# Residual sum, early weight loads and attention's start rearranged in a transformer layer on eight cores

**Profile.** The page is one execution under the profiler, slowest core; times in us unless marked ns, Lnnn a source line. Parts: engine busy times, 40 slices in busy tenths (PEclk is TensorE's granted clock), DMA queues, the critical chain, the costliest instruction groups (busy, mean ns, idle before and its releaser), DMA issues.

```text
span 3248.4 us, 47153 instructions; the slowest of 8 cores (3216.9 to 3248.4 us)
## 1 busy us (share of the span) xinstructions
PE 3127.9 (96%) x15800; PEld 1434.3 (44%) x15800; DVE 2073.2 (64%) x2690; ACT 1024.7 (32%) x1855; POOL 226.3 (7%) x429
## 2 busy tenths in 40 slices
PE   5989999999999999999999999999999999999999
PEld 2434444444444444444444444444444444444444
DVE  4334188867775777767887777667777113477773
ACT  2544333432332233233443323222333000244420
POOL 0001000010100011100001000000000000000000
PEclk8999999999999999999999999999999999999999
DMA  8966766678877577876667776767666765677454
GB/s 229 229 134 154 161 128 130 116 144 151 170 152 203 170 144 148 156 164 130 119 123 145 160 155 136 174 198 151 139 146 129 271 226 162 150 186 194 113 142 138
DMA packets 253001, 517.13 MB, mean 159 GB/s; under 512 B 37968, under 2 KB 156128, under 8 KB 243808
## 3 DMA queue, kind: packets, MB, share of 16 engines
q0 software_dynamic: 61200, 235.43, 40.7%
q1 hardware_dynamic: 188912, 268.21, 28.0%
q10 hardware_dynamic: 2656, 10.49, 1.0%
HBM read 606.03 MB, written 121.40 MB: 224 GB/s over the span
## 4 chain that ended last, share of the span: by engine, by line
PE 77%; DMA 9%; DVE 7%; issue 4%; ACT 2%; SPq 0%; DVEq 0%; ACTq 0%; POOLq 0%
PE p_f L754 40%; PE p_f L730 11%; PE p_gm L622 7%; PE p_f L964 6%; DMA s_hatt<-x_in 2%; PE p_f L849 2%; PE p_o L808 2%; PE p_f L908 1%; DMA d_o<-s_hatt 1%; PE p_sr L849 1%; DVE s_acc L1129 1%; DMA d_g<-s_gs 1%; PE p_o L908 1%; PE p_o L849 1%; DMA s_slab<-wm_in 1%
## 5 line engine op out<-in xcount | busy, mean ns | idle before, releaser
L754 PE MATMUL p_f<-s_F,s_slab 128*128 128x512 bf16 x4784 | 1057.3, 380 | 6.1 <-DVE s_slab L1230 5.6
L754 PEld LDWEIGHTS p_f<-s_F,s_slab 128*128 128x128 bf16 x4784 | 460.4, 98 | 551.8 <-issue 11.4
L754 PE MATMUL p_f<-s_F,s_blk 128*128 128x512 bf16 x2384 | 540.6, 383 | 6.7 <-DVE s_F L1191 3.4
L622 PE MATMUL p_gm<-s_wm,s_xa 128*128 128x512 bf16 x1408 | 314.9, 386 | 40.3 <-ACT s_kv L1569 28.3
L754 PEld LDWEIGHTS p_f<-s_F,s_blk 128*128 128x128 bf16 x2384 | 230.2, 98 | 277.2 <-issue 18.7
L730 PE MATMUL p_f<-s_blk,s_slab 128*128 128x512 bf16 x944 | 224.6, 383 | 10.9 <-DVE s_stA L1201 7.5
L622 PEld LDWEIGHTS p_gm<-s_wm,s_xa 128*128 128x128 bf16 x1408 | 138.8, 99 | 215.6 <-issue 56.1
L964 PE MATMUL p_f<-s_R,s_slab 128*128 128x512 bf16 x1024 | 222.9, 380 | 2.3 <-DMA s_R<-d_hid 2.3
L1669 ACT ACTIVATE s_stA<-s_tm,s_cst 128x512 bf16<-128x512 f32 x188 | 134.4, 720 | 275.0 <-DVE s_tm L1280 186.1
L1129 DVE TENSOR_REDUCE s_acc<-s_prod 128x256 f32<-128x1792 f32 x64 | 207.2, 3238 | 0.0
L1263 DVE TENSOR_TENSOR s_tm<-p_f,s_tm 128x512 f32<-128x512 f32 x64 | 44.2, 691 | 205.3 <-PE p_f L754 195.7
(11 more groups left out here) (225 smaller groups left out, 3691.9 us busy)
## 6 DMA issues: line engine op xcount, KB each, us to landing
s_slab<-h_in POOLq DMA_DIRECT2D x156, 512.0 KB, 6.5
s_ksp<-d_kv SPq DMA_DIRECT2D x192, 256.0 KB, 6.2
s_blk<-h_in POOLq DMA_DIRECT2D x76, 512.0 KB, 7.5
s_slab<-w_in POOLq DMA_DIRECT2D x54, 512.0 KB, 6.0
s_F<-d_frm SPq DMA_DIRECT2D x10, 1920.0 KB, 18.5
d_hid<-s_stA SPq DMA_DIRECT2D x32, 512.0 KB, 3.5
s_slab<-d_w POOLq DMA_DIRECT2D x16, 1024.0 KB, 9.6
d_frm<-s_stA SPq DMA_DIRECT2D x30, 384.0 KB, 4.1
```

Of the source, the lines that this page charges most:

```text
L622: mm = t.matmul(p_gm[gi & 3][:, :], xa3[p][:, kc, tt * 128:(tt + 1) * 128], wm3[m][:, kc, :], start=(kc == 0), stop=(kc == 7))
L754: mm = t.matmul(bank, wt[:, j * 128:(j + 1) * 128], s_F[i // 16][form][:, j * 512:(j + 1) * 512], start=(start and j == 0), stop=(j == 15) ...
```

**Old kernel.**

| | before |
|---|---|
| median of 3 runs | 3249.06 us (3247.07 to 3396.27) |
| profiled execution | 3250.01 us, span 3248.4 us |
| spans of the 8 cores | 3216.9 to 3248.4 us |
| TensorE busy | 3127.9 us (96%) |
| VectorE, ScalarE busy | 2073.2 us (64%), 1024.7 us (32%) |
| TensorE busy, 0 to 100 us | 61.17 us, clock 0.85 |
| TensorE busy, 200 to 300 us | 89.32 us, clock 0.95 |
| TensorE busy, 400 to 420 us | 14.73 of 20 us, clock 0.83 |
| TensorE waits for q's load (p_T, s_qu from d_q) | 5.3 us, once |
| gate and up units, 2880 to 3040 us | TensorE idle for 13.4 us |
| TensorE busy, 2600 to 2800 us (last matrix) | 200.00 us |
| one early weight load by GpSimd (s_wm from wm_in) | 26.3 us median to landing, 2 MB read |

**Task.**

```python
xn = layernorm(x)                                  # x: (2, 8192, 1024)
# attention layer: 44 fixed offsets back (0..32, 48, 64, ... 1536), 16 heads of 64
a = rmsnorm(xn); q, k, v = split(a @ w_qkv)
alpha = softmax(q . k[t - offset] / 8 + pos_bias)  # offsets before the start are masked
o = sum(alpha * v[t - offset]); g = sigmoid(a @ w_gate + b_gate)
y = xn + (o * g) @ w_out
y = y + (silu(rmsnorm(y) @ w_ffn_gate) * (rmsnorm(y) @ w_ffn_up)) @ w_ffn_down   # 2816 wide
# second branch, ternary weights with a scale for each output
h = silu(xn @ w1.T * s1) * (xn @ w2.T * s2)        # 4096 wide
h = gelu(h @ h1.T * sh1); h = gelu(h @ h2.T * sh2) # 4096 x 4096 each
return x + y + h @ w3.T * s3
```

**Change tried.** It has five parts.

- x is loaded into the last matrix's output buffers ahead of each eviction, and the eviction scales and adds in one instruction. The sum in the units has two terms, in three pairs of buffers, and loads are issued two tiles ahead.
- GpSimd issues the attention weights 4 to 7 each after an x block has landed. Conversions start two tiles later; those of wo follow those of w3.
- VectorE narrows the second weight slab before the first block's variance.
- A form of W (G12) is kept in a part of s_tm and no longer in s_stA, so its first write in the second half waits for ScalarE's last C22 and not for the store of s_stA.
- Attention's first point is 5 instead of 3.

```diff
+    g12_up = s_tm[:, 1024:1536].bitcast(BF16)[:, 0:512]
...
-    trio = [[s_ps[0][:, :], s_ps[1][:, :], s_hatt[:, 18 * OWN:19 * OWN].bitcast(F32)],
-            [s_hatt[:, c * OWN:(c + 1) * OWN].bitcast(F32) for c in (19, 20, 21)]]
+    duo = [[s_ps[0][:, :], s_ps[1][:, :]]] + [[s_hatt[:, c * OWN:(c + 1) * OWN].bitcast(F32) for c in (k, k + 1)] for k in (18, 20)]
...
-    base = [3 + u * (n_used - 3) // NU for u in range(NU)]
+    base = [5 + u * (n_used - 5) // NU for u in range(NU)]
...
         cast(0)
         narrow(0)
+        narrow(1)
         v.wait_ge(q_cst, 16)
         variance(0)
         center(0)
         scaled(0)
-        narrow(1)
         narrow(2)
...
             if r and oc == 0:
-                v.wait_ge(q_spA, spA[31])
+                v.wait_ge(a_h, a_out(31, "C22"))
             F = in_place(0, oc // 2)
             for b in range(2):
-                dst = F["B2" + "12"[b]] if oc & 1 else (tA["G12"] if b else F["B11"])
+                dst = F["B2" + "12"[b]] if oc & 1 else (g12_up if b else F["B11"])
...
-        def partial_sum(m):
-            tile = m // 2
-            a, b, c = trio[tile & 1]
-            if m % 2 == 0:
-                v.wait_ge((q_pa, q_pb)[tile & 1], 48 * (tile // 2 + 1))
-                v.tensor_add(a, a, b).then_inc(v_ps, 1)
-            else:
-                v.wait_ge(v_ps, m)
-                v.tensor_add(a, a, c).then_inc(v_ps, 1)
+        def partial_sum(tile):
+            a, b = duo[tile % 3]
+            v.wait_ge(q_pl[tile % 3], 32 * (tile // 3 + 1))
+            v.tensor_add(a, a, b).then_inc(v_ps, 1)
...
-            if 2 <= n <= 17:
-                partial_sum(2 * (n - 2) + 1)
...
             if 1 <= n <= 16:
-                partial_sum(2 * (n - 1))
+                partial_sum(n - 1)
...
-                if n_w3 >= 4:
-                    v.wait_ge(q_o1[i], 16 * (n_w3 // 4))
-                v.tensor_scalar(s_oo[i][:, :], p_f[G & 1][:, :], cst(C_S3 + oc), None, ALU.mult).then_inc(v_p, 1)
+                v.wait_ge(q_o1[i], 32 * (n_w3 // 4) + 16)
+                v.scalar_tensor_tensor(s_oo[i][:, :], p_f[G & 1][:, :], cst(C_S3 + oc), s_oo[i][:, :],
+                                       ALU.mult, ALU.add).then_inc(v_p, 1)
...
         load_x(2)
+        g.wait_ge(*x_at(2))
         load_wm(4)
+        load_x(3)
+        g.wait_ge(*x_at(3))
         load_wm(5)
-        load_x(3)
         load_wm(6)
+        load_x(4)
+        g.wait_ge(*x_at(4))
         load_wm(7)
-        for b in range(4, NB):
+        for b in range(5, NB):
             load_x(b)
...
-        for k in range(N_HALO + 1, 4 * NB):
+        for k in range(N_HALO + 3, 4 * NB):
...
-                elif 33 <= n < 41:
-                    convert_wo(n - 33)
+                elif n >= 33 and n_wo < 8:
+                    convert_wo(n_wo)
+                    n_wo += 1
...
+        def load_x_tile(k):
+            hf, oc = k // 8, k % 8
+            if k >= 4:
+                s.wait_ge(q_o1[k & 3], 32 * (k // 4))
+            s.dma_start(s_oo[k & 3][:, :].rearrange("p (b t) -> p b t", b=2),
+                        x_in.ap().rearrange("b p c t -> p c b t")[:, oc, HB + 2 * hf:HB + 2 * hf + 2, :]).then_inc(q_o1[k & 3], 16)
...
+        for k in range(4):
+            load_x_tile(k)
         last_matrix(0)
...
+        def fetch_terms(tile):
+            hf, oc = tile // 8, tile % 8
+            for term, buf in zip((d_o1, d_r1), duo[tile % 3]):
+                s.dma_start(buf, term.ap()[oc][:, hf * 1024:(hf + 1) * 1024]).then_inc(q_pl[tile % 3], 16)
+
+        for tile in range(3):
+            fetch_terms(tile)
         for tile in range(16):
...
+            s.wait_ge(v_ps, tile + 1)
             if tile:
-                store_sum(tile - 1)
-        store_sum(15)
+                s.wait_ge(q_ps, 16 * tile)
+            s.dma_start(d_o1.ap()[tile % 8][:, tile // 8 * 1024:(tile // 8 + 1) * 1024], duo[tile % 3][0]).then_inc(q_ps, 16)
+            if 1 <= tile < 14:
+                fetch_terms(tile + 2)
```

More of the change, by code:

```diff
@@ L330, in build_nc @@
     q_rl, q_os = [sem(f"q_rl{i}") for i in range(7)], [sem(f"q_os{i}") for i in range(7)]
-    q_pa, q_pb, q_ps, v_ps = sem("q_pa"), sem("q_pb"), sem("q_ps"), sem("v_ps")
+    q_pl, q_ps, v_ps = [sem(f"q_pl{i}") for i in range(3)], sem("q_ps"), sem("v_ps")
     t_stat, t_gm, t_f, t_h, t_p = sem("t_stat"), sem("t_gm"), sem("t_f"), sem("t_h"), sem("t_p")
@@ L1206, in forms_up @@
             F = in_place(0, j)
-            forms(n_up(r, j), F["B11"], tA["G12"], F["B21"], F["B22"], F)
+            forms(n_up(r, j), F["B11"], g12_up, F["B21"], F["B22"], F)
         def forms_h(g):
@@ L1272, in pair @@
                 v.wait_ge(a_h, a_out(g - 1, "C22"))
+            else:
+                v.wait_ge(v_t, n_up(r, 16))
             v.tensor_add(t3, X, t2).then_inc(v_e, 1)
@@ L1390, in unit @@
                 for i in range(4):
-                    v.wait_ge(q_o1[i], 16 * 4)
+                    v.wait_ge(q_o1[i], 32 * 4)
             out("C11", s_pc[0][1][:, :])
@@ L1863, in gpsimd_prog @@
                 up(0, k - (4 * NB - 6))
-        n_w3c = n_early - 24
+        n_w3c, n_wo = n_early - 24, 0
         for r in range(2):
@@ L2110, in last_matrix @@
                     store_o1(k - 1)
+                if k >= 2 and k + 2 < 16:
+                    load_x_tile(k + 2)
                 if hf == 1 and oc & 1:
@@ L2144, in sync_prog @@
         for i in range(4):
-            s.wait_ge(q_o1[i], 16 * 4)
+            s.wait_ge(q_o1[i], 32 * 4)
         s.wait_ge(v_xn2, 32)
         s.wait_ge(t_o, 32)
-        def store_sum(tile):
-            s.wait_ge(v_ps, 2 * tile + 2)
-            s.dma_start(d_o1.ap()[tile % 8][:, tile // 8 * 1024:(tile // 8 + 1) * 1024], trio[tile & 1][0]).then_inc(q_ps, 16)
-        for tile in range(16):
[L2154 to L2163, removed]
+        def fetch_terms(tile):
[4 more added lines that the diff above has]
+            fetch_terms(tile)
+        for tile in range(16):
+            s.wait_ge(v_ps, tile + 1)
             if tile:
-                store_sum(tile - 1)
-        store_sum(15)
+                s.wait_ge(q_ps, 16 * tile)
+            s.dma_start(d_o1.ap()[tile % 8][:, tile // 8 * 1024:(tile // 8 + 1) * 1024], duo[tile % 3][0]).then_inc(q_ps, 16)
+            if 1 <= tile < 14:
+                fetch_terms(tile + 2)
         s.wait_ge(q_ps, 16 * 16)
```

**Predicted.** It took TensorE, busy 3127.9 of 3248.4 us, as the bound, with time only in its idle and reduced-clock stretches. Sum: 3249 - (8 + 8 + 6 + 9 + 14) + 3 = 3207 us, range 3190 to 3230 us.

**After the run.** Change in run time: -0.4%.

| | before | changed |
|---|---|---|
| median of 16 runs | 3255.69 us (3247.07 to 3807.59) | 3244.78 us (3232.09 to 3526.62) |
| median of the undisturbed runs among them | 3251.8 us | 3237.1 us |
| ratio, 95% interval | | 0.996 (0.995 to 0.9969) |
| profiled execution, its span | 3250.01 us, 3248.4 us | 3244.36 us, 3242.5 us |
| spans of the 8 cores | 3216.9 to 3248.4 us | 3198.8 to 3242.5 us |

The account below looks back on a forecast made before the run.

Parts of the forecast that it names:

- What bounds the kernel: Whole kernel: TensorE is busy 3127.9 of 3248.4 us, so time can come only from its idle stretches and reduced-clock work.
- Opening: Kernel start: holding attention-weight loads until x has landed frees the weight slab; with the earlier narrowing, 8 us back.
- block loop: Block loop: six conversions later and weight loads spread out shorten TensorE's wait for ScalarE's evictions; 8 us back.
- The way to slower: First own block: loads in series, last weight lands after first use, TensorE stands about 26 us, removed waits return; 3266 us.
- Attention two points later: First matrices: saves the 5 us that TensorE waits for q, and a little clock; 6 us in the sum.
- G12 away from the store: Second half's start: W's first gated eviction no longer waits for the hidden tile's 11.2 us store; 9 us saved.
- x under a full TensorE: Last matrix: the x loads run under a full TensorE and cost 1 us.
- Units: Gate and up units: without x's transfer and with two tiles fetched ahead, most of the 16.7 us wait goes; 14 us with clock.
- Later conversions: Conversions moved later: they cost 2 us.

**Why the gain was a third of the forecast.**

The forecast was 3207 us, 1.3% faster, with a range of 3190 to 3230 us. Measured was a ratio of 0.996, with a median of 3237.1 us against 3251.8 us. The main cause: the change did take 32 us off the cores that set the end, 14.5 us before the first W step and 17.8 us in the gate and up units, and 21 us of that came back. 12.1 us came back in the last matrix, where x's loads held the output buffers, and 9.3 us between the first W step and the last matrix, where attention's new place cost some 7.5 us. In a second execution of the changed kernel 36.4 us were gained and 13.3 us came back (9.6 and 3.7 us). With attention's first point back at 3 and x left out of the last matrix the kernel took 3213.0 us, against 3226.9 us of the changed kernel on the same chip.

- **What bounds the kernel: right.** TensorE worked 3127.9 of 3248.4 us before, and what was gained or lost lay in its waits and in the clock behind them.
- **Opening, 8 us, and block loop, 8 us: the sum right, the split wrong, so in part luck.** The cores that are behind came to the first W step 14.5 us earlier, 17.1 us in the second execution. Of that, 12.2 us (12.9 us) came before the second halo block, and only 2.3 us (4.2 us) after it. In the block loop the first own block took 10.9 us more and the next 13.4 us less (10.7 and 8.9 us as the mean of all cores): the wait on stores did not go, it moved. In the changed kernel a store of a k and v tile was in flight for 22.4 us from 125.89 us; behind it ScalarE waited 15.3 us and TensorE 11.7 us.
- **The way to slower, that a weight lands after its first use: did not happen.** No wait for those loads stands among TensorE's waits. Its 3266 us can't be worked out from what it says either: 26 us on top of 3207 us is 3233 us with no removed wait back, and 3275 us with all of them back.
- **Attention two points later, 6 us saved: wrong, and with x's loads one of the two largest misses.** The step took the wait on q's load as bound to the point, and looked only at attention's start. The wait shrank from 5.3 to 0.8 us, but the first unit's stall went with attention: on core 3 the second output of the first W took 16.5 us before, and in the changed kernel the fourth took 16.2 us. The first eight outputs took 65.8 us instead of 68.9 us (means of all cores), so 3 us were saved there. The loads of k and v were issued 8 us earlier and let VectorE start only 3 us earlier, at 401.2 us against 404.4 us. Their median time in flight was 10.6 us against 7.1 us. The W steps that now ran ahead of attention had three weight loads in the queues in that stretch instead of one; that these slowed them was not tried by itself.

  What the step missed besides is that the whole list of pieces shifts against the W and H steps. The last 24 outputs of the first W took 180.6 us instead of 176.2 us on every core, and those of the second 181.4 us instead of 177.2 us. In the first W of one core six waits of at most 0.8 us, on ScalarE's activation and VectorE's gated eviction, made 4.0 us of it. Seven H steps took 181.2 us instead of 176.8 us, by late copies of q, k and the gated output, but other steps of that loop made it up. Four executions with attention at 5 took 2143.0 to 2148.9 us from the first W step to the last matrix, and two with attention at 3 and all else of this stage the same 2133.8 and 2140.8 us. The place costs some 7.5 us there; the size is uncertain, since the same program differs from itself by up to 7 us. In the kernel before, the move alone was worth nothing (0.9994, 0.9971 to 1.0017).
- **G12 away from the store, 9 us: right mechanism, counted beside a gain that overlaps it.** With attention at 3, the first two outputs of the second W took 14.7 us with G12 in its new place and 23.5 us in the kernel before, 8.8 us less; the two kernels differ in the conversions too. With attention at 5 it was only from 18.4 us to 16.6 or 17.0 us. Attention's move had already got 5.1 us of the same wait, so the sum counted it twice. With attention at 5 TensorE also waited up to 5.8 us for the load of the normalized x at this start (up to 3.3 us with G12 in its old place); with attention at 3 no core had that wait.
- **x under a full TensorE, 1 us: wrong.** The last matrix's first eight tiles took 125.7 us instead of 113.6 us on the cores that are behind (123.2 us in the second execution); without x's loads they took 115.0 us. The step looked at whether TensorE and VectorE had room for the work, and they had. It did not add the round of a buffer: after the first eviction 6.9 us until the store was issued, 38.9 us of the store in flight, 18.9 us of x's load. That made the fifth tile's eviction 17.4 us late. TensorE can work one tile of 13.8 us ahead and waited 5.2 us. The four tiles around it took 8.5 us longer; the first two tiles took 3.6 us longer, of which 1.4 us was there without x's loads too. Before, the same store took 38.1 us and landed 2.5 us before the eviction that needed the buffer. The cores that are ahead lost nothing (113.8 and 114.0 us): there the same store took 27.2 to 29.6 us, and 37.9 to 38.9 us on the cores behind. The Trainium skill, page "HBM Reference", section "Specifications (TRN2)", says that the two cores of a pair share the bandwidth of their memory. The trace fits that in so far as one core of each pair had the slower store; how the bandwidth was split was not measured here, and no run shows that the sharing is the cause.
- **Units, 14 us with the clock: right.** 17.8 us on the cores that are behind. VectorE's additions had waited 19.4 us for x's load, and that wait is gone; TensorE's wait on VectorE in the units went from 16.7 to 3.2 us. With three terms put back it was 16.0 us and the units took 287.0 us. Between two kernels without x in the last matrix, on one chip, two terms instead of three took 3219.8 us instead of 3234.6 us. That the terms are also fetched further ahead was not tried apart from the third term.
- **Later conversions, 2 us lost: not tried by themselves.** The first H loop, into which they moved, took 827.9 us before. With attention at 3 and the later conversions it took 830.6 and 833.8 us. With attention at 5 it took 830.4 us with the old conversions and 832.3 to 838.2 us with the later ones. So some 2 to 8 us may be theirs; that stays open.

Whether the part on x is a net gain is open too: by the stages it is 7 us, and the ratios with it (0.9938) and without it (0.9927) don't tell it apart from none.

**What to carry to other kernels.**

When a load is added into a buffer that is also stored from, add up the whole round of that buffer (eviction, the store's wait to be issued, store in flight, load in flight) at the slowest landing that the trace shows for that stretch, and hold it against the time between two uses and what TensorE can work ahead; room on the engines says nothing of it. When work that is interleaved by a list of points is moved to avoid one stall, look at where each of its pieces meets the other engines' order in the steady loop too, and count whole loops, not a few steps of one: here 4 us in each of the two W loops outweighed the 3 us that the start saved. Where two edits act on the same wait, count it once. And run the changed kernel's profile twice: here a stage of the same program differed by up to 7 us, as much as the effect looked for.

**What the runs showed of the hardware that I had not expected.**

- A 0.5 MB store that mostly lands in 7 to 10 us took 38.9 us while the second half's operand was coming in (four loads of 2 MB, issued by ScalarE, median 26.7 us to landing). It took about as long without x's loads (38.1 us before). The slowest landing of a store or load of these buffers was 45 to 50 us in the kernel before, in the changed one and without x's loads alike.
- The two cores of a pair are not alike in one execution: 3239.4 and 3208.9 us, 3242.5 and 3216.1 us, and so on, and which one is behind changes between executions. A mean over eight cores hides a loss that falls on four: the last matrix's loss was 6.2 us by the mean and 12.1 us on the cores that set the time. The page "DMA: Bandwidth & Descriptors" of the Trainium skill, section "Measured (HBM→SBUF, 128 partitions, SWDGE, issued from GpSimd)", gives each core about half the domain's bandwidth when both stream. No run here had one core alone.
- The same program gave 0.996 (0.995 to 0.9969) in one set of runs and 0.9938 (0.9916 to 0.9959) in another. Differences of 0.2% between kernels are then worth telling only beside each other.
